# A patch embedding, attention and two expert layers on one core: a shared column product for tokens 1 and 2, and the place of the weight quantisation

**Profile.** How to read it: one execution, slowest core, us unless ns; L and a number is a source line. 1 busy time by engine, 2 the same in 40 slices (tenths; PEclk the granted TensorE clock), 3 DMA queues, 4 the chain that set the end, 5 groups by cost and what they waited for, 6 DMA issues and landing times.

```text
span 602.4 us, 12484 instructions
## 1 busy us (share of the span) xinstructions
PE 496.7 (82%) x4400; PEld 459.9 (76%) x4401; DVE 321.3 (53%) x1041; ACT 205.3 (34%) x440; POOL 154.6 (26%) x148
## 2 busy tenths in 40 slices
PE   4999999986533686899999399858999999999950
PEld 4999996566532485799998386758999999999950
DVE  1668999778999797222221265894222222222207
ACT  3630014866993156234334051261211112211110
POOL 1592000000001000656543100006444444453120
PEclk9999999999557676899999789969999999999985
DMA  8985000000008222487779910022666656667026
GB/s 312 408 335 151 30 1 1 1 3 1 0 1 268 75 105 106 130 211 191 174 227 319 300 54 1 1 105 59 205 201 184 191 167 168 194 180 208 28 67 274
DMA packets 39939, 84.86 MB, mean 141 GB/s; under 512 B 7190, under 2 KB 22850, under 8 KB 38866
## 3 DMA queue, kind: packets, MB, share of 16 engines
q1 hardware_dynamic: 32498, 72.81, 37.0%
q0 software_dynamic: 7392, 11.41, 8.5%
HBM read 70.33 MB, written 13.86 MB: 140 GB/s over the span
## 4 chain that ended last, share of the span: by engine, by line
PE 69%; DVE 16%; DMA 7%; ACT 4%; issue 2%; SPq 1%; POOL 0%; DVEq 0%; ACTq 0%; POOLq 0%
PE ps L1125 18%; PE ps L1101 13%; PE ps L879 13%; PE ps L1109 6%; DMA made<-xT,to_i 3%; DVE h L1910 2%; PE ps L819 2%; PE ps L994 1%; DMA arena<-tok_w 1%; PE ps L1092 1%; PE ps L966 1%; DVE xT L1757 1%; PE ps L967 1%; PE ps L844 1%; PE ps L859 1%
## 5 line engine op out<-in xcount | busy, mean ns | idle before, releaser
L1125 PE MATMUL ps<-arena,xn 128*128 x696 | 123.1, 328 | 2.0 <-ACT xn L769 2.0
L1125 PEld LDWEIGHTS ps<-arena,xn 128*128 128x128 f32 x696 | 111.8, 190 | 4.1 <-issue 3.9
L508 POOL DMA_INDIRECT xT<-rows,from_i x58 | 56.3, 971 | 170.9 <-DVE from_i L1771 125.9
L523 POOL DMA_INDIRECT made<-xT,to_i x58 | 67.9, 1170 | 100.0 <-DVE xT L1809 65.7
L879 PE MATMUL ps<-arena 128*128 128x192 f32 (+1 forms) x588 | 85.9, 336 | 8.8 <-ACT arena L549 8.7
L879 PEld LDWEIGHTS ps<-arena 128*128 128x128 f32 (+1 forms) x588 | 83.9, 197 | 9.5 <-ACT arena L549 8.4
L1101 PE MATMUL ps<-xn,arena 128*128 128x128 f32 x696 | 88.0, 278 | 0.0
L1101 PEld LDWEIGHTS ps<-xn,arena 128*128 128x128 f32 x696 | 86.1, 194 | 0.0
L772 ACT ACTIVATE xn<-ps 128x384 f32<-128x384 f32 x78 | 32.6, 493 | 141.4 <-PE ps L1111 115.0
L1797 DVE COPY xn<-ps 128x128 f32<-128x128 f32 x58 | 16.9, 292 | 117.2 <-PE ps L1093 116.0
L769 ACT ACTIVATE xn<-ps,b_all 128x128 f32<-128x128 f32 x114 | 30.8, 389 | 62.5 <-PE ps L1111 50.9
(11 more groups left out here) (372 smaller groups left out, 768.6 us busy)
## 6 DMA issues: line engine op xcount, KB each, us to landing
arena<-ffn_a SPq DMA_DIRECT2D x58, 384.0 KB, 3.8
arena<-ffn_b SPq DMA_DIRECT2D x116, 96.0 KB, 4.1
arena<-x_blocks SPq DMA_DIRECT2D x16, 384.0 KB, 7.0
arena<-x_strips SPq DMA_DIRECT2D x3, 1536.0 KB, 12.0
arena<-ffn SPq DMA_DIRECT2D x4, 1152.0 KB, 11.9
rows<-xn SPq DMA_DIRECT2D x8, 384.0 KB, 2.3
arena<-made SPq DMA_DIRECT2D x4, 768.0 KB, 6.5
arena<-tok_w SPq DMA_DIRECT2D x8, 288.0 KB, 7.3
```

The lines of the kernel that those rows point to most:

```text
L508: pool.indirect_dma_start(sx[:, k % 6], None, F["src"], bass.IndirectOffsetOnAxis(from_i[:, k:k + 1], 0)).then_inc(sem(f"sx_in{k % 6}"), 16)
L523: pool.indirect_dma_start(F["made"], bass.IndirectOffsetOnAxis(to_i[:, k:k + 1], 0), yo[:, k % 3], None, compute_op=(ALU.add, ALU.bypass)[ ...
L1125: mm = pe.matmul(ps[:, result_bank(k, N), 0:DIM], hT[:, u % 2, 128 * c:128 * c + 128], F["w2"][:, bass.ds(e2 + DIM * c, DIM)], start=(c == ...
```

**Timings so far.**

- median of three runs: 601.01 us
- the profiled execution, its own time: 604.2 us
- its span in the trace: 602.4 us
- PE / PEld busy: 496.7 us (82%) / 459.9 us (76%)
- DVE busy: 321.3 us (53%)
- ACT / POOL busy: 205.3 us (34%) / 154.6 us (26%)
- granted TensorE clock, mean: 0.899

**Task.**

```python
shifts = ((1, -1, 1, -1), (-1, 1, -1, 1), (-1, 1, 1, -1), (1, -1, -1, 1))
parts = [x] + [_shift2d(x, HALF * s[2], HALF * s[0]) for s in shifts]      # HALF = 8 pixels
xc = jnp.concatenate(parts, axis=1)                                        # 15 channels
patches = ...                                                              # 16 tokens of 16 x 16 x 15
xn = (patches - mu) * jax.lax.rsqrt(var + LN_EPS) * ln_gamma + ln_beta
h = jnp.einsum('bnp,dp->bnd', xn, W) + b                                   # DIM = 192

def _fq_weight_int8(w):
    scale = jnp.maximum(jnp.maximum(-mn, mx) / 127.5, EPS)                 # per row of w
    return jnp.clip(jnp.round(w / scale), -128.0, 127.0) * scale
qkv = layernorm(h) @ _fq_weight_int8(w_qkv).T + b_qkv
...                                                                        # scores, softmax, projection
```

**Patch.** Token 1 of a row uses block columns 1 to 4 and token 2 columns 3 to 6. In y1 and y2 token 1 now takes columns 1 and 2 less columns 3 and 4, token 2 takes columns 5 and 6 less columns 3 and 4, and both add one product of columns 3 and 4 with the sum of two weights each. That product stands in 2 x 96 PSUM columns behind the row's own and is made in two halves. GpSimd forms the summed weights, VectorE the column differences (into strip 0, which is free by then) and the additions. The attention weights are loaded ahead of blocks 8 to 15 and quantised between blocks 7 and 8; the last two token rows are added and normalised one after the other instead of together; some turns, subtractions and copies change their order.

```diff
+        def both_ps(name):
+            return ps[:, SUM_AT[name]:SUM_AT[name] + 2, 2 * DIM:2 * DIM + DIM // 2]
...
@@ SyncE @@
             sp.dma_start(xs[:, 2], x_strips[:, 2]).then_inc(sem("x_in2"), 16)
-            blocks_in(8, 16)
             for tile, part, row, n in QKV_TILES:
                 sp.dma_start(wnat[part:part + n, tile, :], qkv_w[row:row + n, :]).then_inc(sem("wnat_in"), 16)
+            for c in range(2):
+                sp.dma_start(wnat[0:96, 5 + c, :], proj_w[96 * c:96 * c + 96, :]).then_inc(sem("wnat_in"), 16)
+            blocks_in(8, 16)
...
@@ GpSimd, behind w_sums @@
+            pool.wait_ge(sem("beta_scaled"), 8)
+            for P in range(2):
+                pool.tensor_tensor(w_sh[:, 6 * P:6 * P + 6, :], wg[:, 12 * P:12 * P + 6, :], wg[:, 12 * P + 6:12 * P + 12, :],
+                                   ALU.add).then_inc(sem("w_cols"), 1)
...
@@ ScalarE @@
+            act.wait_ge(sem("wfq_int"), 1)
+            for t in range(5):
+                ins = act.activation(wnat[:, t, :], wnat[:, t, :], ACT.Copy, scale=stat[:, 80 + t:81 + t])
+            ins.then_inc(sem("wfq_ready"), 1)
             first_norms(0)
             first_norms(1)
             turned(0)
             turned(1)
-            act.wait_ge(sem("wfq_int"), 1)
-            ...
+            first_norms(2)
             for mt in range(3):
                 queries(0, mt)
-            first_norms(2)
             first_norms(3)
+            turned(2)
             queries(1, 0)
-            turned(2)
+            queries(1, 1)
             turned(3)
-            for mt in (1, 2):
-                queries(1, mt)
+            queries(1, 2)
...
@@ TensorE @@
+            def column_products(name, strip, P, stage):
+                if stage < 2:
+                    for j, b in (((0, 1), (3, -1), (3, 1)), ((0, 0), (0, 2), (3, 0)))[stage]:
+                        for c in range(CH):
+                            mm = part(name, j, strip, slice(0, 128), w_of(P, b, c), b, c)
+                elif stage == 2:
+                    for half in range(2):
+                        cols = slice(96 * half, 96 * half + 96)
+                        for k in range(2 * CH):
+                            mm = pe.matmul(both_ps(name)[:, half, :], xs[:, strip, 3 + k // CH, 128 * (k % CH):128 * (k % CH) + 128],
+                                           w_sh[:, 6 * P + k, cols], start=False, stop=k == 2 * CH - 1, skip_group_check=True)
+                else:
+                    for d, (j, b) in enumerate(((1, -1), (1, 0), (2, 1), (2, 2))):
+                        for c in range(CH):
+                            mm = part(name, j, 0, slice(0, 128), w_of(P, b, c), 4 * P + d - 2 * j, c)
+                return mm
...
-                for b in COLS:
-                    if n >= 3 and b in (-1, 0):
-                        pe.wait_ge(sem("x_less"), 2 * (n - 3) + 1 + (b == 0))
+                for stage, b in enumerate(COLS):
+                    if n >= 3:
+                        pe.wait_ge(sem("w_cols"), n - 2)
+                        pe.wait_ge(*((sem("x_less"), 2 * (n - 3) + 1 + min(stage, 1)) if stage < 3 else (sem("x_cols"), n - 2)))
...
                     if (name, b) == ("y2", 2):
                         ...
                         turned_weights(0, slice(0, 128))
+                        pe.wait_ge(sem("m2_out"), 1)
+                        turned_weights(1, slice(128, DIM)).then_inc(sem("wT_ps"), 1)
+                    if n >= 3:
+                        mm = column_products(name, strip, P, stage)
+                        continue
...
-            pe.wait_ge(sem("m2_out"), 1)
-            turned_weights(1, slice(128, DIM)).then_inc(sem("wT_ps"), 1)
...
                     if n == 5:
-                        transposes(2)
                         transposes(3)
...
             qk(0)
+            transposes(2)
             qk(1)
...
@@ VectorE @@
             for m in range(16):
+                if m == 8:
+                    dve.wait_ge(sem("wnat_set"), 1)
+                    dve.wait_ge(sem("wnat_in"), 128)
+                    attention_weights()
...
@@ token_row @@
+                for k in range(max(n, 2), n + count):
+                    i = TOK_ROWS[k]
+                    for t in (4 * i + 1, 4 * i + 2):
+                        halves = h[:, t, :].rearrange("p (a b) -> p a b", a=2)
+                        ins = dve.scalar_tensor_tensor(halves, both_ps(f"y{i}"), y[:, t:t + 1], halves, ALU.mult, ALU.add)
+                    link(ins)
...
@@ less @@
+                dve.wait_ge(sem("x_less"), 2 * n + 2)
+                x = xs[:, strip]
+                for d, at in ((0, 1), (2, 5)):
+                    ins = dve.tensor_tensor(xs[:, 0, 4 * n + d:4 * n + d + 2], x[:, at:at + 2], x[:, 3:5], ALU.subtract)
+                ins.then_inc(sem("x_cols"), 1)
...
+            less(0, 1)
             dve.wait_ge(sem("tok_bc_ready"), 1)
             affine(0)
             affine(3)
-            less(0, 1)
             token_row(0)
             less(1, 3)
             token_row(1)
-            dve.wait_ge(sem("wnat_set"), 1)
-            dve.wait_ge(sem("wnat_in"), 128)
-            attention_weights()
             affine(1)
             affine(2)
...
-            token_row(2, 2)
+            token_row(2)
+            token_row(3)
```

More of the change, by code:

```diff
@@ L376, in _ @@
             sp.dma_start(xs[:, 2], x_strips[:, 2]).then_inc(sem("x_in2"), 16)
+            for tile, part, row, n in QKV_TILES:
+                sp.dma_start(wnat[part:part + n, tile, :], qkv_w[row:row + n, :]).then_inc(sem("wnat_in"), 16)
+            for c in range(2):
+                sp.dma_start(wnat[0:96, 5 + c, :], proj_w[96 * c:96 * c + 96, :]).then_inc(sem("wnat_in"), 16)
             blocks_in(8, 16)
             for tile, part, row, n in QKV_TILES:
-                sp.dma_start(wnat[part:part + n, tile, :], qkv_w[row:row + n, :]).then_inc(sem("wnat_in"), 16)
                 col = 128 * tile + part
                 sp.dma_start(wT1[K1:K1 + 1, col:col + n], qkv_b[:, row:row + n]).then_inc(sem("bias_in"), 16)
-            for c in range(2):
-                sp.dma_start(wnat[0:96, 5 + c, :], proj_w[96 * c:96 * c + 96, :]).then_inc(sem("wnat_in"), 16)
             for c in range(2):
@@ L594, in _ @@
             turned(1)
-            act.wait_ge(sem("wfq_int"), 1)
-            for t in range(5):
-                ins = act.activation(wnat[:, t, :], wnat[:, t, :], ACT.Copy, scale=stat[:, 80 + t:81 + t])
-            ins.then_inc(sem("wfq_ready"), 1)
             act.wait_ge(sem("wT_ps"), 1)
@@ L873, in _ @@
                 for j in range(GRID):
-                    left[name, j] = 3 * runs * sum(0 <= 2 * j + b < NB for b in COLS)
+                    shared = name in ("y1", "y2") and j in (1, 2)
+                    left[name, j] = 6 if shared else 3 * runs * sum(0 <= 2 * j + b < NB for b in COLS)
             def part(name, j, strip, rows, w, b, c):
@@ L1330, in _, with attention_weights, scale_error, each @@
             dve.tensor_tensor(w_row, wg[:, 0:12, :], wg[:, 12:24, :], ALU.add).then_inc(sem("w_row"), 1)
+            wmx, wmn, wsc, wiv = (stat[:, 64 + 8 * n:71 + 8 * n] for n in range(4))
+            def attention_weights():
+                dve.tensor_reduce(wmx, wnat[:], AX.X, ALU.max)
+                link(dve.tensor_reduce(wmn, wnat[:], AX.X, ALU.min, negate=True))
+                link(dve.tensor_tensor(wsc, wmx, wmn, ALU.max))
+                wabs, whi, wer, wlo = wmx, wmn, stat[:, 232:239], stat[:, 224:231]
+                link(dve.tensor_copy(wabs, wsc))
+                link(dve.tensor_scalar(wsc, wsc, 1 / 127.5, None, ALU.mult))
+                def scale_error():
+                    link(dve.tensor_scalar(whi.bitcast(U32), wsc.bitcast(U32), 0xFFFFF000, None, ALU.bitwise_and))
+                    dve.tensor_tensor(wlo, wsc, whi, ALU.subtract)
+                    link(dve.scalar_tensor_tensor(wer, whi, 127.5, wabs, ALU.mult, ALU.subtract))
+                    link(dve.scalar_tensor_tensor(wer, wlo, 127.5, wer, ALU.mult, ALU.add))
+                scale_error()
+                link(dve.scalar_tensor_tensor(wsc, wer, -1 / 127.5, wsc, ALU.mult, ALU.add))
+                scale_error()
+                link(dve.scalar_tensor_tensor(wlo, wabs, 2.0 ** -18 / 127.5, wer, ALU.mult, ALU.is_ge))
+                link(dve.tensor_scalar(wlo, wlo, 127.0, None, ALU.add))
+                link(dve.tensor_scalar(wsc, wsc, FQ_EPS, None, ALU.max))
+                link(dve.reciprocal(wiv, wsc))
+                def each(ap):
+                    return ap.unsqueeze(2).to_broadcast([128, 7, DIM])
+                w = wnat[:]
+                link(dve.tensor_tensor(w, w, each(wiv), ALU.mult))
+                link(dve.scalar_tensor_tensor(w, w, -127.4999, w, ALU.is_le, ALU.subtract))
+                link(dve.tensor_scalar(w, w, ROUND, ROUND, ALU.add, ALU.subtract))
+                for t in range(7):
```

(33 more changed lines are left out.)

**Estimate beforehand.** TensorE leads, but nearly full VectorE (39.3 + 80.6 + 7.4 = 127.3 against 124.24) and TensorE's own path (127 to 128) delay the scores: 3.9 us saved are swallowed, 3.3 us added, giving 604.3 us, range 601.5 to 607.0.

**Outcome.** The edit cost 2.7% of the run time.

| | before | after |
|---|---|---|
| median | 601.70 us (10 runs) | 618.96 us (10 runs) |
| ratio, 95% interval | | 1.0268 (1.0229 to 1.0308) |
| profiled execution, its own time / its span | 604.2 / 602.4 us | 620.6 / 618.8 us |
| DVE busy | 321.3 us | 337.1 us |
| PE busy | 496.7 us | 495.5 us |

The change costs 17.3 us by the medians. The span grows by 16.4 us and the start of the scores (the first product of L994 before, of L1025 after) slips by 17.55 us, so the whole loss lies ahead of them.

A forecast was written before the change was run, and what follows sets the result against it.

The forecast's parts named there:

- TensorE leads, and the sharing saves it 2.5 to 3.9 us: Embedding products of both middle rows: TensorE runs without a gap; sharing saves 3.9 us at half price, otherwise 2.5 us.
- VectorE is nearly full, the quantisation ahead of block 8 delays the token scales, and TensorE waits ahead of y1: VectorE from 38.38 us: blocks end some 12 us later, near 60.5, first subtraction near 71; TensorE, done about 67.8, waits.
- The quantisation takes 11.94 us wherever it stands: Weight quantisation on VectorE: its old 11.94 us (79.34 to 91.28) was kept for the place ahead of block 8.
- 7.4 us of new VectorE work: Added on VectorE: column differences 3.5 us, four additions 1.4 us, a second layer norm about 2.5 us.
- The weights land at 39.3 us: Attention weights' load ahead of block 8: estimated to land at about 39.3 us, taking the place of block 8's transfer.
- VectorE's 5.3 us of idle time behind 38.38 us is filled: VectorE from 38.38 us to the last keys at 124.24: the sum counted 80.6 us of work without the 5.3 us idle.
- 39.3 + 80.6 + 7.4: VectorE to the end of the last keys: weights' landing, old work and new work give 127.3 us, 3.1 us later.
- the forecast end of the keys, 127.3: End of the last keys on VectorE, ahead of the scores: forecast at 127.3 us against 124.24 before.
- The way to the other side: the saving survives: Weights land earlier, VectorE's work is shorter than summed, TensorE keeps 2 us: 599 us; chance of faster 0.13.

**Why the prediction was right in direction and wrong in size.**

The main cause of the 17.3 us: the change puts the quantisation of the weights into VectorE's serial chain in front of y1, the product of the first middle row of tokens, which TensorE cannot start before VectorE has subtracted a strip, and it puts it where GpSimd is adding. There it takes 20.77 us in place of 11.94. With the change whole, but GpSimd's sums left out so that nothing collides with the quantisation, it took 11.94 us, the scores started 10.1 us earlier, and the ratio fell from 1.0268 to 1.0107, which is 9.7 of 16.1 us. The 6.4 us left are the place of the quantisation and the new VectorE work; no run parts these two.

The same marks of VectorE's timeline in both traces make up the 17.55 us by which the scores slip:

| stretch on VectorE | before | after | difference |
|---|---|---|---|
| block 8, or the weights, landed | 38.38 | 40.18 | +1.80 |
| quantisation | 11.94 | 20.77 | +8.83 |
| blocks 8 to 15 | 10.24 | 10.55 | +0.31 |
| two stretches with the column differences | 9.57 | 13.27 | +3.70 |
| last two token rows | 9.47 | 13.84 | +4.37 |
| all else, waits included | | | -1.5 |

This is VectorE's own account; the chain that ended last takes only part of it. That chain leaves VectorE at 104.7 us, at the end of the second token row's layer norm, and runs on TensorE from 106.82 us. VectorE reached the end of that norm 25.85 us later than before (105.19 us against 79.34): 1.80 at the start, the whole quantisation of 20.77, which used to stand behind the norm, 0.31 for the blocks, 3.70 with the column differences, less 0.7 for the token scales and a wait. 8.2 us of that TensorE could take up, since before the change it turned that row 9.8 us after its norm and now 1.6 us. The rest, 17.68 us, is the loss. The 4.37 us of the last two token rows are not on the chain: TensorE works without a gap beside them, and VectorE waits 0.98 and 1.74 us for it afterwards.

Point by point:

- *TensorE leads, and the sharing saves it 2.5 to 3.9 us.* The saving was real and at the low end. Twelve products of half width are 24 instructions in 2.65 us (from 89.96 to 92.61 us), 0.110 us each against 0.1625 at full width: 68% of the price, not half. That saves 1.25 us in a row, 2.5 us in both. In the changed kernel the second row saved only 0.4 us: its 24 instructions took 3.54 us (108.48 to 112.02) against 3.90, with a granted clock of 0.54 from 108.5 to 110.5 us. None of it reaches the end.
- *VectorE is nearly full, the quantisation ahead of block 8 delays the token scales, and TensorE waits ahead of y1.* Right as a mechanism. The blocks were to end near 60.5 us and ended at 71.5, so the wait was put at about 3 us and was 13.24; behind y1 TensorE waited 1.12 and 2.08 us more. With the quantisation moved and nothing else the wait was 10.64 us, and that kernel took 613.94 us.
- *The quantisation takes 11.94 us wherever it stands.* This is the step that failed. The duration was carried from a place where GpSimd was idle to one where it adds without a pause until 54.6 us. With GpSimd's two column sums made to wait until the quantisation was done, it fell to 14.70 us and the time to 611.49 us. The kernel before did the older part of this GpSimd work at the same time, until 48.9 us, beside block statistics, which it does not disturb.
- *7.4 us of new VectorE work.* Measured 3.70 + 4.37 = 8.1 us: nearly right as a size, but only the 3.70 stand on the chain that ended last.
- *The weights land at 39.3 us.* They landed at 40.18, 0.9 us later.
- *VectorE's 5.3 us of idle time behind 38.38 us is filled.* Wrong: 4.6 us of idle time were left (0.30 and 1.61 us for blocks, 0.98 and 1.74 us for TensorE). The sum of the landing, VectorE's old work and its new work, 39.3 + 80.6 + 7.4, assumed that a delayed engine never waits again, but the transfers and products it waits for start from its own progress and moved with it. 0.9, 8.8 and 4.6 us, with 0.7 for the new work, make the 14.5 us between the forecast end of the keys, 127.3, and the 141.79 us measured, to half a microsecond.
- *The way to the other side: the saving survives.* No run supports it. The sharing alone took 611.66 us, and 607.91 us (ratio 1.0103) with GpSimd's sums out of the way. It gives VectorE about 5 us of work (3.7 of column differences, 1.5 of additions) and put the weights 4.9 us later there, for 2.5 us on TensorE.

The parts do not add up. The sharing alone lost 9.6 us and the quantisation's move alone 11.8, both together 17.3. The traces suggest why, though no run parts it out: in each the same GpSimd work hit VectorE in another place, and the wait of TensorE for late weights in the first is one that the move takes away.

The Trainium skill, page "SBUF — State Buffer", section "Who interferes with whom", says that VectorE and GpSimd share one pair of ports under an exclusive lock: an instruction of VectorE with two SBUF inputs, or in a two-port mode, waits for a GpSimd instruction that reads SBUF and got the pair first, for its whole length, and a reduction never does. The trace agrees for the step with two inputs (L1385, over 7 elements), which took 2.55 us in place of 0.17 beside additions of 2.6 us, and for the reduction over the weights, 1.55 us beside GpSimd against 1.54 without. The next step (L1386), with a single input, took 2.55 us too, which fits the rule if it ran in a two-port mode; no run here shows the mode of so short a step.

**What to carry to other kernels.**

A duration read from a trace belongs to its neighbours too: before moving a chain of small VectorE steps, look at what GpSimd does at the new time, since every step may wait for a whole GpSimd instruction, as two steps of 0.17 us did here for 2.55 us each. Look also at what the new place stands in front of: behind the second row's norm TensorE did not wait for the 11.94 us of quantisation, and in front of y1 they stood in its way in full. Block statistics bore it here at no cost, so such work is a good neighbour for GpSimd's additions and a chain of 0.17 us steps a bad one. And where the other engine's chain sets the release, shortening TensorE by giving that engine twice the time it saves loses, also without any collision.

**What the runs showed of the hardware.**

Two GpSimd additions of 2.6 us that nobody waits for cost the whole kernel 1.8 us (ratio 1.0041, from 1.0007 to 1.0075), by holding up two VectorE steps of 0.27 us for 2.08 and 2.65 us; 16 block statistics beside the same additions took 4.25 us, as alone.

A standstill of TensorE is paid twice. In the changed kernel, the stretches of the stillness, of the restart and of the time after it (us, busy time of PE, PEld, DVE, ACT and POOL, then the granted clock, the DMA share and GB/s):

```profile
68.00:81.00 13.00, 0.47 (x3) 0.18 (x2) 11.65 (x50) 0.00 (x0) 0.00 (x0) 0.68 0.55 167
81.00:90.00 9.00, 8.29 (x37) 8.32 (x38) 8.86 (x19) 0.00 (x0) 0.00 (x0) 0.70 0.01 2
90.00:100.00 10.00, 9.63 (x67) 9.33 (x65) 9.48 (x28) 0.98 (x2) 0.00 (x0) 1.00 0.00 1
```

After 13.24 us of stillness, 36 instructions took 8.25 us (81.71 to 89.96 us), 0.23 us each against 0.1625 at the granted clock of 1.00: 2.4 us lost on top of the wait. The granted clock was 0.50, the level of 1.2 GHz, from 81.7 to 85.7 us, and 1.00, the level of 2.4 GHz, from 87.7 us on. After a wait of 4.07 us, in the kernel without GpSimd's sums, the same 36 took 7.41 us; after a wait of 2.93 us, in the kernel before with the two additions that nobody waits for, 18 instructions took 3.19 us, as before the change. The length of the last wait alone does not tell: a wait of 2.08 us, with one of 1.12 us before it, was followed by a clock of 0.53 in the changed kernel (106.8 to 108.7 us), and the 24 half-width instructions took 3.70 us; with the column sums made to wait for the quantisation the clock after the same 2.08 us (and 1.25 us before it) was 1.00, and they took 2.81 us.
